# A graph layer with routed experts: its seven slabs of node tiles cut 4, 4, 4, 4, 4, 3, 2 instead of 4, 4, 4, 4, 3, 3, 3

**Profile.** One profiled execution on the slowest core, in us unless ns is written; L12 is line 12 of the kernel. 1 busy time (PEld: TensorE's weight loads), 2 busy tenths in 40 slices (PEclk: granted clock), 3 DMA queues, 4 the chain that ended last, 5 costly groups with the idle time before them and its releaser, 6 DMA issues.

```text
span 872.0 us, 14592 instructions
## 1 busy us (share of the span) xinstructions
PE 781.5 (90%) x4782; PEld 622.9 (71%) x4782; DVE 541.4 (62%) x1814; ACT 398.7 (46%) x920; POOL 447.9 (51%) x456
## 2 busy tenths in 40 slices
PE   2699879999999999967999989998999999998996
PEld 1487647767676677845777767776778788887886
DVE  6867652665647575784857485758475656557653
ACT  4366452433434343323444535453535556455553
POOL 5477765767777758588756577777710000000000
PEclk9999989999999999988999999999999999999999
DMA  8646532333333323632323333343311000000000
GB/s 217 191 121 228 151 91 63 101 89 105 99 102 105 100 76 109 184 100 79 96 76 99 117 99 96 115 133 101 100 37 35 1 14 30 1 19 1 11 9 18
DMA packets 41102, 76.73 MB, mean 88 GB/s; under 512 B 8307, under 2 KB 26399, under 8 KB 41028
## 3 DMA queue, kind: packets, MB, share of 16 engines
q0 software_dynamic: 18816, 51.41, 20.4%
q1 hardware_dynamic: 21864, 23.78, 9.1%
q10 hardware_dynamic: 348, 0.60, 0.3%
HBM read 66.16 MB, written 9.60 MB: 87 GB/s over the span
## 4 chain that ended last, share of the span: by engine, by line
PE 70%; DVE 17%; issue 5%; ACT 3%; DMA 2%; POOL 2%; DVEq 0%; SPq 0%; ACTq 0%
PE ps_big L760 21%; PE ps_row L760 12%; PE ps_agg L769 6%; PE ps_agg L880 6%; PE ps_big L863 5%; DVE h_hl L1463 4%; PE ps_row L870 3%; PE ps_tr L897 3%; PE ps_att L897 3%; PE ps_row L838 2%; PE ps_big L813 2%; PE ps_agg L760 2%; PE ps_att L822 2%; POOL msg L690 1%; DMA ew_raw<-in_ew 1%
## 5 line engine op out<-in xcount | busy, mean ns | idle before, releaser
L690 POOL DMA_INDIRECT msg<-xn_rows,srcT x392 | 390.8, 997 | 156.3 <-issue 108.9
L760 PE MATMUL ps_row<-ew_hl,h_hl 128*125 128x256 f32 x900 | 123.1, 290 | 17.7 <-DVE h_hl L1463 17.7
L1463 DVE TENSOR_TENSOR h_hl<-h_whole,h_hl 128x500 fp32r<-128x500 f32 (+1 forms) x168 | 100.5, 622 | 60.7 <-ACT h_whole L1099 49.3
L760 PEld LDWEIGHTS ps_row<-ew_hl,h_hl 128*125 128x125 f32 x900 | 113.9, 188 | 29.6 <-issue 26.0
L1098 ACT ACTIVATE h_hl<-ps_big,eb_sb 128x500 fp32r<-128x500 f32 (+1 forms) x146 | 93.8, 642 | 84.4 <-PE ps_big L760 79.2
L760 PE MATMUL ps_big<-h_hl,ew_hl 128*128 128x500 f32 (+1 forms) x504 | 112.5, 372 | 3.4 <-DVE h_hl L1463 3.4
L760 PEld LDWEIGHTS ps_big<-h_hl,ew_hl 128*128 128x128 f32 x504 | 89.5, 188 | 15.4 <-issue 5.5
L1099 ACT ACTIVATE h_whole<-ps_big,eb_sb 128x500 f32<-128x500 f32 (+1 forms) x146 | 92.8, 635 | 0.0
L760 PE MATMUL ps_big<-x_hl,ew_hl 128*128 128x500 f32 (+1 forms) x372 | 90.8, 393 | 0.3
L1471 DVE SCALAR_TENSOR_TENSOR resid<-ps_row,gates_all,resid 125x256 f32<-125x256 f32 x150 | 72.2, 482 | 28.9 <-PE ps_row L760 25.6
L1067 ACT COPY sums<-ps_agg 128x256 f32<-128x256 f32 x98 | 36.5, 373 | 112.5 <-PE ps_agg L769 111.8
(11 more groups left out here) (250 smaller groups left out, 1238.6 us busy)
## 6 DMA issues: line engine op xcount, KB each, us to landing
msg<-xn_rows,srcT POOLq DMA_INDIRECT x392
ew_raw<-in_ew SPq DMA_DIRECT2D x18, 256.0 KB, 4.4
xn_columns<-xnT SPq DMA_DIRECT2D x5, 625.0 KB, 6.6
resid<-in_x SPq DMA_DIRECT2D x5, 560.0 KB
out_rows<-resid SPq DMA_DIRECT2D x4, 500.0 KB
xn_rows<-xn_rows SPq DMA_DIRECT2D x3, 560.0 KB
xn_slab<-xn_columns SPq DMA_DIRECT2D x3, 500.0 KB, 4.2
xn_slab<-xn_columns SPq DMA_DIRECT2D x3, 375.0 KB, 3.6
```

The lines of the kernel that those rows point to most:

```text
L690: nc.gpsimd.indirect_dma_start(out=msg[:, place, :], out_offset=None, in_=xn_dram[:, :], in_offset=bass.IndirectOffsetOnAxis(ap=srcT[:, q ...
L760: last = nc.tensor.matmul(out, w, x, start=(k == 0), stop=(k == len(steps) - 1 and not more))
L1463: nc.vector.tensor_tensor(out=hl[:, 1, m, 0:w], in0=whole[:, 1, m, 0:w], in1=hl[:, 0, m, 0:w].bitcast(F32), op=ALU.subtract).then_inc(lo, 1)
```

**Timings so far.**

- median time: 872.19 us
- the profiled execution's own time: 873.8 us
- its span, first to last instruction: 872.0 us
- mean granted TensorE clock: 0.982 of full speed
- TensorE matmul (PE) busy: 781.5 us, 90%
- TensorE weight load (PEld) busy: 622.9 us, 71%
- VectorE (DVE) busy: 541.4 us, 62%
- ScalarE (ACT) busy: 398.7 us, 46%
- GpSimd (POOL) busy: 447.9 us, 51%, none of it in the last quarter

**Task.**

```python
# x: 3125 nodes x 256; 50000 edges (src, dst, weight); 6 experts of 256 -> 256 -> 256 -> 256, two chosen per node
xn = _layernorm(x)
x = x + gnn(xn, src, dst, edge_weight) + linear_attention_block(xn)      # gnn: segment sum over edges, two products,
                                                                         # each row divided by its norm
f = _layernorm(x)
gates = router(f)                                    # relu(f @ rw1 + rb1) @ rw2 + rb2, softmax, top 2, softmax
h1 = relu(f @ expert_w1[e] + expert_b1[e])           # for each of the 6 experts
h2 = relu(h1 @ expert_w2[e] + expert_b2[e])
out = x + sum over e of gates[e] * (h2 @ expert_w3[e] + expert_b3[e])
```

**Patch.** Slab 4 takes tiles 16 to 19 instead of 16 to 18, slab 5 tiles 20 to 22 instead of 19 to 21, slab 6 tiles 23 and 24 instead of 22 to 24. E steps of the last slab are 250 columns wide instead of 376. In `outputs` the second o step of the next expert's first layer comes ahead of the third Y, as before, and in a slab of two tiles ahead of the second.

```diff
-    SLABS = ((0, 4), (4, 4), (8, 4), (12, 4), (16, 3), (19, 3), (22, 3))
+    SLABS = ((0, 4), (4, 4), (8, 4), (12, 4), (16, 4), (20, 3), (23, 2))
...
         n = SLABS[s][1]
         for t in range(n):
-            if following and t in (0, 2):
-                yield ("o", *following, 0, t // 2)
+            if following and t in (0, min(2, n - 1)):
+                yield ("o", *following, 0, min(t, 1))
             yield ("Y", s, e, t)
```

**Effect.** New time over old: 0.996, so close to no change.

The change takes 869.24 us (median of 20 runs, 865.43 to 873.14) against 872.29 us before (20 runs beside them, 869.77 to 875.19). The ratio is 0.996, with a 95% interval of 0.9946 to 0.9974: 3.05 us less, faster by 0.35%. 870.8 us was predicted, in a range of 868.8 to 873.2.

What follows compares the result with a forecast made beforehand. TensorE was taken to bound the slabs, so only its idle time counted: -2.6 (slab 4) + 1.5 (expert waits) + 0.4 (gates) - 0.4 (final wait) - 0.3 (tail) = -1.4 us, so 870.8 us, range 868.8 to 873.2.

Steps and rivals of the forecast that it cites:

- There is no penalty for products of 250 columns: Last slab, two tiles wide: six products of 250 columns start within 0.78 us, 130 ns each, with no visible penalty.
- Slab 4 goes from 4.7 to about 2.1 us of idle time: Slab 4, widened from three tiles to four: TensorE's idle time falls to that of slab 3's window, -2.6 us.
- Slab 3 preparing four tiles and slab 5 preparing two cancel: Slabs 3 and 5: the effects of preparing four tiles and two tiles should cancel, so no term in the sum.
- The last slab pays 1.5 us more in waits, and 0.4 for the gates: Two-tile last slab: waits of 0.5 to 0.6 us per expert, +1.5 over six; gates' transposes +0.4 us.
- an estimate of 3.25: Last slab: chain from a second layer's start to the first Y, scaled to 250 columns, 3.25 us; matmuls cover 3.12.
- The sum is one of idle time: Whole change: matmul work stays the same and narrow products carry no penalty, so only TensorE's idle time counts.
- The shorter tail gives 0.3 us: End of the kernel: a little more goes with the shorter tail, -0.3 us, besides -0.4 for the final wait.
- within 0.2%: Whole kernel: outcome within 0.2%, chance 0.46; faster by over 0.2% had 0.43, slower by over 0.2% had 0.11.
- The rival: Two-tile last slab: ScalarE and VectorE chain sets the pace, expert 6.1 us instead of 5.3, +4.8, 875.6 us; no separate chance.

**Why the prediction was right in direction, and too small.**

**The cause.** The change took 3.05 us off the median, and 3.79 off the traces from the first neighbour product of slab 4 to the end. The largest part comes from slab 4, which is four tiles wide instead of three: TensorE's idle time in it fell from 4.68 to 2.82 us. In a slab of three tiles, VectorE's chain of small operations for the next slab's statistics and router delays the differences that TensorE's third layer waits for, and a short wait of 0.28 us stands at the experts' second layers; four tiles of matmuls hide a part of the one and all of the other. The two-tile slab stands last, where nothing is prepared, and a shorter tail gives another 0.8 us.

What shows it: with VectorE's chains shortened (two of three steps of the square root and the router's two picks left out) and nothing else changed, the old cut took 867.22 us instead of 871.95. With the chains shortened and the short waits of three-tile slabs taken away by a reordering of VectorE, slab 4 lost 3.07 us three tiles wide and 1.24 us four tiles wide: the difference, 1.83 us, is what its width had hidden. With the last two slabs swapped to 4, 4, 4, 4, 4, 2, 3, so that the two-tile slab prepares another, the waits behind these chains rose from 0.64, 0.83 and 0.81 us to 1.70, 1.90 and 1.23, and the kernel took 872.61 us, part of it because the granted clock fell after these waits.

With both edits the two cuts took 862.52 (old) and 862.11 us (new), so the lead nearly went. Of that, 2.4 us are not the cause taken away: the reordering freed the old cut's last slab of five short waits, and the new one's two-tile last slab keeps them.

**There is no penalty for products of 250 columns: right.** Twelve products of 250 columns follow each other in about 1.47 us in the last slab, 123 ns each; 130 ns was read from an earlier stage.

**Slab 4 goes from 4.7 to about 2.1 us of idle time: right in kind.** It went from 4.68 to 2.82, -1.86 instead of -2.6. The target of 2.1 was read from slab 3's window, which lacks the wait of 0.68 us for the last gathered sum that slab 4's window holds before and after.

**Slab 3 preparing four tiles and slab 5 preparing two cancel: nearly.** Their idle time changed by +0.51 and -0.76 us.

**The last slab pays 1.5 us more in waits, and 0.4 for the gates: the first of these failed.** I had expected waits of 0.5 to 0.6 us for each two-tile expert. There is one listed wait, of 0.28 us, as with three tiles, and an expert takes 5.06 us, not 5.3. The chain from the start of a second layer to the third layer takes 3.12 us (852.35 to 855.47) against an estimate of 3.25, and the matmuls in between cover all of it but about 0.1 us. The gates' transposes do wait, 0.34 us. In sum the idle time of the last slab ahead of its final wait rose by about 0.6 us, not by 1.9: 3.23 to 3.50 us in all, while the final wait fell from 1.81 to 1.49. That puts 1.3 us back on the side of the gain.

**The sum is one of idle time: this step failed too.** TensorE's busy time, as the profile counts it, fell by 1.17 us for the same work. A wait costs more than the number beside it. When a reordering of VectorE alone took the five short waits of 0.27 to 0.29 us from the old cut's last slab, its window fell by 2.37 us, 0.47 for each, and 1.07 of that was busy time. By my count of the rows the change has four waits fewer (24 instead of 28), about 0.8 us by that surcharge; that this is the main part of the 1.17 is argued, not shown.

**The shorter tail gives 0.3 us: under-sized.** From the last third layer to the end the idle time fell from 4.90 to 4.11 us, -0.8.

Put together: -1.86 and -0.25 for slabs 3 to 5, +0.59 and -0.32 in the last slab, -0.79 in the tail, -1.17 of busy time: -3.80 us in the traces, -3.05 in the medians, where -1.4 was forecast. The two largest misses, 1.3 us of waits that did not come and 1.2 us of busy time that I had not counted, point the same way; slab 4 gave 0.7 us less than forecast and hid part of them. The time fell inside the range, but the outcome given the largest chance, within 0.2%, is not the one that came. The rival, two tiles paced by ScalarE and VectorE at 6.1 us an expert, did not come: an expert took 5.06 us.

How the gain in slab 4 splits between chain and short wait stays open: in three-tile slabs that prepare, the one takes the other's place. Nor was the new cut run with the chains alone shortened. With the short waits alone removed from the old cut, slab 5 fell only from 54.26 to 53.80 us and its chain waits grew from 0.64, 0.83 and 0.81 to 1.16, 1.35 and 1.36.

The chain is long because its operations are many, not large. On VectorE a step of the square root takes 0.16 us, and the next begins 0.20 us after its start, for two tiles' columns as for four, so a narrow slab prepares little faster. The Trainium skill, page "VectorE: DVE Perf Modes", section "The TRN2 errata — SBUF-src ops pay a fixed extra latency per instruction", has a measured fixed term of about 150 cycles at 0.96 GHz for each instruction, an estimate of 0.16 us; this trace agrees.

**What to carry to other kernels.**

When work is cut into uneven pieces, ask what each piece must hide. Put the narrow piece where it prepares nothing, here the last place, and give full width to those that carry a chain of small operations on another engine. A wait that vanishes may only uncover the next one, so read the waits of a stage again after each edit, and count more for a wait than the idle time listed beside it. When an edit meant to remove a cause makes two kernels equal, compare them stage by stage: here over half of the swing came from a stage in which only one of them had something to lose.

**What the runs showed that was not expected.**

In this kernel the granted clock of TensorE fell inside a run of waits. In the profiled execution with the two-tile slab one place earlier, where it prepares another, it was 1.00 up to 799 us, 0.88 and then 0.50, the lower level of 1.2 GHz, after the waits of 1.70 and 1.90 us. Windows of 2 us there:

```profile
797.00:799.00 2.00, 0.98 (x9) 0.79 (x7) 1.76 (x10) 1.55 (x4) 0.00 (x0) 1.00 0.00 0
799.00:801.00 2.00, 1.12 (x8) 1.15 (x9) 1.07 (x5) 0.00 (x0) 0.00 (x0) 0.88 0.04 8
801.00:803.00 2.00, 1.23 (x6) 0.93 (x5) 1.53 (x5) 0.00 (x0) 0.00 (x0) 0.50 0.00 0
...
807.00:809.00 2.00, 1.77 (x14) 1.57 (x12) 1.00 (x4) 1.86 (x6) 0.00 (x0) 0.91 0.00 0
```

Twelve products of 250 columns took 2.90 us there instead of 1.64. The stretch of this trace is 5.5 us above that of the change, where the medians differ by 3.4, and nine of the ten runs of that kernel had a mean clock of 0.977 or 0.973, below the 0.981 of the tenth. The Trainium skill, page "TensorE: Matmul & The Clock Gate", section "HAM oscillation — how this bites in real kernels", describes short bursts of matmuls between waits for transfers, of which each starts again at the slow clock. This trace agrees in that the clock fell between waits, though here they were waits for VectorE.
